# Attention mask added on VectorE instead of by a TensorE matmul, in a gated cross-attention and mixture-of-experts block

## The diff under test

The mask's row is loaded onto all 128 partitions and turned into -1e30 or 0 on all of them. The mask matmul goes; the score matmuls each start their own part of the bank. In front of the row maximum VectorE adds the mask to the first 64 columns of each of the four pairs in PSUM, and waits for its own addition before the maximum. GpSimd no longer clears the mask tile and the one-row matrix.

```diff
-        mask_u8 = sb("mask_u8", [1, 2, GT], U8)
+        mask_u8 = sb("mask_u8", [P, 2, GT], U8)
         mask_g = sb("mask_g", [P, 2, GB, S], BF16)
-        first_row = sb("first_row", [P, P], BF16)
...
-                sp.dma_start(mask_u8[:, p], mask[n * GB:(n + 1) * GB].rearrange("b s -> (b s)").unsqueeze(0)
+                sp.dma_start(mask_u8[:, p], mask[n * GB:(n + 1) * GB].rearrange("b s -> (b s)").partition_broadcast(P)
                              ).then_inc(in_tok[p], 16)
...
-            const(pool.memset(first_row[:], 0.0))
-            const(pool.memset(mask_g[:], 0.0))
             pool.wait_ge(const_step, count[0])
-            const(pool.memset(first_row[0:1], 1.0))
-            pool.sem_inc(mask_cleared, 1)
...
             def scores(g, p, u, i, early):
                 hf, b = divmod(i, GB)
                 if i == 0:
-                    pe.wait_ge(mask_ready, g + 1)
                     pe.wait_ge(xt_copied, g + 1)
...
                 s = sc_bank[i % 2][:].rearrange("p (j k) -> p j k", j=PAIRS)
-                pe.matmul(s[:, :, 0:S], first_row[:], mask_g[:, p, b:b + 1].broadcast_to((P, PAIRS, S)),
-                          start=True, stop=False, skip_group_check=True)
                 for j in range(PAIRS):
                     h = 2 * (PAIRS * hf + j)
                     mm = pe.matmul(s[:, j], flat(q[:, p, b, h:h + 2]), XT[:, p, b],
-                                   start=False, stop=j == PAIRS - 1, skip_group_check=True)
+                                   start=True, stop=True)
                 mm.then_inc(s_done, 1)
...
-                dve.tensor_scalar(mask_g[0:1, p].rearrange("a b s -> a (b s)"), mask_u8[:, p], MASKED, MASKED,
+                dve.tensor_scalar(mask_g[:, p].rearrange("a b s -> a (b s)"), mask_u8[:, p], MASKED, MASKED,
                                   ALU.mult, ALU.subtract).then_inc(mask_ready, 1)
...
-            def row_max(u, i, early):
+            def row_max(u, i, early, g, p):
+                if i % HALVES == 0:
+                    dve.wait_ge(mask_ready, g + 1)
                 dve.wait_ge(s_done, u + 1)
+                keys = sc_bank[i % 2][:].rearrange("p (j k) -> p j k", j=PAIRS)[:, :, 0:S]
+                dve.tensor_tensor(keys, keys, mask_g[:, p, i % GB:i % GB + 1].broadcast_to((P, PAIRS, S)), ALU.add
+                                  ).then_inc(s_masked, 1)
+                dve.wait_ge(s_masked, u + 1)
                 if not early:
                     dve.wait_ge(norm_done, u - 1)
                 dve.tensor_reduce(neg_max[:, i % 2], sc_bank[i % 2][:].rearrange("p (j k) -> p j k", j=PAIRS),
                                   AX_X, ALU.max, negate=True).then_inc(max_done, 1)
```

More of the change, by code:

```diff
@@ L222, in flamingo_block @@
         q_done, q_copied = sem("q_done"), sem("q_copied")
-        mask_cleared, mask_ready = sem("mask_cleared"), sem("mask_ready")
+        mask_ready, s_masked = sem("mask_ready"), sem("s_masked")
         s_done, max_done, exp_done = sem("s_done"), sem("max_done"), sem("exp_done")
@@ L1167, in _ @@
             ln_stats(0, 0, 1)
-            dve.wait_ge(mask_cleared, 1)
             group_mask(0, 0)
@@ L1290, in group @@
                     if not (not more and i == 7):
-                        row_max(u + 1, i + 1, start and i < 1)
+                        row_max(u + 1, i + 1, start and i < 1, g + i // 7, p if i < 7 else 1 - p)
                     if not (start and i < 2):
@@ L1316, in group @@
                         place(g - 2, p)
-            row_max(0, 0, True)
+            row_max(0, 0, True, 0, 0)
             schedule(dve, group)
```

## The computation

```python
xn = layer_norm(x, g1, b1)             # the context, 32 x 64 x 128
ln_lat = layer_norm(latents, g2, b2)   # x of the block, normalised, 32 x 64 x 128
q = ln_lat @ Wq
kv = jnp.concatenate([xn, ln_lat], axis=1) @ Wkv
...
weight = jnp.einsum('bhld,bhnd->bhln', q * scale, k * scale)
full_mask = jnp.concatenate([mask, jnp.ones((b, l), dtype=bool)], axis=1)
weight = jnp.where(full_mask[:, None, None, :], weight, neg)
weight = jax.nn.softmax(weight, axis=-1)
out = jnp.einsum('bhln,bhnd->bhld', weight, v)
...
x = x + tanh(g_xattn) * out @ Wout
x = x + tanh(g_ffn) * moe(layernorm(x))   # 8 experts, top 2, with a capacity
```

## The kernel as it stood

| | before |
|---|---|
| median of 3 runs | 451.06 us (447.06, 451.06, 451.15) |
| the profiled execution's own time | 449.29 us |
| its span in the profile | 447.5 us |
| busy in the span: TensorE, VectorE, ScalarE, GpSimd | 387.1, 289.7, 299.1, 224.5 us |
| busy in 140 to 180 us (40 us): TensorE, VectorE, ScalarE, GpSimd | 38.07, 30.21, 31.53, 22.36 us |
| the same in 60 to 100 us (40 us) | 36.07, 24.52, 30.48, 15.53 us |

### Profiler output for the unedited kernel

The page is one execution under the profiler, slowest core; times in us unless marked ns, Lnnn a source line. Parts: engine busy times, 40 slices in busy tenths (PEclk is TensorE's granted clock), DMA queues, the critical chain, the costliest instruction groups (busy, mean ns, idle before and its releaser), DMA issues.

```text
span 447.5 us, 8806 instructions
## 1 busy us (share of the span) xinstructions
PE 387.1 (87%) x2769; PEld 353.2 (79%) x2769; DVE 289.7 (65%) x806; ACT 299.1 (67%) x962; POOL 224.5 (50%) x294
## 2 busy tenths in 40 slices
PE   4699889989989989989989999896989999999820
PEld 3598669879979979978979988684889899999810
DVE  2515756658867767767767667778955565655447
ACT  3269868778778777777878777746755665566541
POOL 5413533623673573573484363454435666667640
PEclk9999989989989999999999999998799999999985
DMA  6991000003102102103003003026311111110076
GB/s 192 229 245 53 26 1 0 26 0 107 38 24 84 38 24 82 35 24 94 0 25 95 3 24 96 1 82 202 112 64 40 51 53 50 52 51 32 22 210 189
DMA packets 48293, 31.06 MB, mean 69 GB/s; under 512 B 3037, under 2 KB 45291, under 8 KB 48256
## 3 DMA queue, kind: packets, MB, share of 16 engines
q1 hardware_dynamic: 45648, 26.39, 22.1%
q0 software_dynamic: 2304, 4.20, 2.6%
q10 hardware_dynamic: 304, 0.01, 0.0%
HBM read 18.51 MB, written 12.62 MB: 70 GB/s over the span
## 4 chain that ended last, share of the span: by engine, by line
PE 51%; POOL 13%; DVE 13%; issue 12%; DMA 6%; ACT 2%; SPq 2%; POOLq 0%; DVEq 0%
PE sc L896 11%; PE pxb L815 10%; PE q L815 8%; PE yb L815 7%; PE tr L905 6%; POOL y_tokens L605 5%; DMA y_tokens<-ye,row_i 4%; DVE px L1142 3%; POOL probs L515 3%; POOL hid L595 2%; PE sc L892 2%; DVE neg_max L1188 1%; PE q L1016 1%; DMA y_pick<-y_tokens 1%; DVE ewt L1142 1%
## 5 line engine op out<-in xcount | busy, mean ns | idle before, releaser
L689 ACT ACTIVATE probs<-sc,neg_max 128x128 f32<-128x128 f32 x256 | 90.5, 366 | 41.6 <-DVE neg_max L1188 40.1
L515 POOL TENSOR_TENSOR probs<-probs,rsums 128x512 f32<-128x512 f32 x64 | 66.8, 1043 | 54.0 <-DVE rsums L1193 53.9
L896 PE MATMUL sc<-XT,q 128*128 128x128 f32 x512 | 70.3, 282 | 0.0
L815 PE MATMUL q<-lat_t,A 128*128 128x256 f32 x360 | 58.8, 301 | 11.4 <-DVE lat_t L1142 10.8
L1188 DVE TENSOR_REDUCE neg_max<-sc 128x4 f32<-128x512 f32 x64 | 44.2, 691 | 36.0 <-PE sc L896 26.5
L896 PEld LDWEIGHTS sc<-XT,q 128*128 128x128 f32 x512 | 65.9, 201 | 0.3
L815 PE MATMUL pxb<-probs_t,X 128*128 128x512 f32 x192 | 63.6, 441 | 2.5 <-DVE px L1142 2.3
L1142 DVE TENSOR_TENSOR probs_t<-tr,probs_t 128x512 fp32r<-128x512 f32 x64 | 43.9, 685 | 22.7 <-ACT probs_t L697 22.1
L815 PEld LDWEIGHTS q<-lat_t,A 128*128 128x128 f32 x360 | 48.0, 196 | 12.7 <-issue 7.9
L785 ACT ACTIVATE silu<-sc 128x320 f32<-128x320 f32 x64 | 28.0, 438 | 41.5 <-PE q L815 41.4
L815 PE MATMUL yb<-px,Bw 128*128 128x256 f32 x384 | 55.3, 285 | 0.2 <-DVE px L1142 0.2
(11 more groups left out here) (186 smaller groups left out, 743.7 us busy)
## 6 DMA issues: line engine op xcount, KB each, us to landing
x_slots<-empty SPq DMA_DIRECT2D x1, 2580.0 KB, 19.8
xe<-x_slots SPq DMA_DIRECT2D x8, 322.5 KB, 3.1
y_tokens<-empty SPq DMA_DIRECT2D x1, 2048.0 KB, 24.9
y_pick<-y_tokens SPq DMA_DIRECT2D x8, 256.0 KB, 4.9
ew_early<-in_L_ffn_wi_gate_dram SPq DMA_DIRECT2D x5, 256.0 KB, 2.7
ew_early<-in_L_ffn_wi_up_dram SPq DMA_DIRECT2D x5, 256.0 KB, 3.1
ew_early<-in_L_ffn_wo_dram SPq DMA_DIRECT2D x5, 256.0 KB, 3.6
tok<-in_ctx_dram SPq DMA_DIRECT2D x8, 128.0 KB
```

What stands on the lines that cost most here:

```text
L515: pool.tensor_tensor(probs[:, i % 2], probs[:, i % 2], rsums[:, i % 2].unsqueeze(2).broadcast_to((P, PAIRS, P)), ALU.mult).then_inc(norm_d ...
L689: act.activation(probs[:, r, j], sc_bank[r][:, j * P:(j + 1) * P], ACT.Exp, bias=neg_max[:, r, j:j + 1], accum_out=sums[:, r, j:j + 1]).th ...
L815: mm = pe.matmul(o, w(a), v(b), start=start and t == 0, stop=stop and t == 2, **kw)
L896: mm = pe.matmul(s[:, j], flat(q[:, p, b, h:h + 2]), XT[:, p, b], start=False, stop=j == PAIRS - 1, skip_group_check=True)
```

## A guess before measuring

TensorE was taken to bound most softmax units, with VectorE not far behind. The terms -6.8 + 6.5 + 2.5 + 2 = +4.2 us led to a forecast of 455 us, from 446 to 465.

## Timing with the edit

Slower: a run takes 2.5% more time than it did.

| | before | after |
|---|---|---|
| median | 449.57 us of 4 runs (447.06 to 451.15) | 457.04 us of 4 runs (456.94 to 460.77) |
| ratio | | 1.0249, 95% interval 1.0184 to 1.0315 |
| profiled execution: time, span | 449.29, 447.5 us | 457.07, 455.2 us |
| busy: TensorE, VectorE, ScalarE, GpSimd | 387.1, 289.7, 299.1, 224.5 us | 381.1, 314.7, 293.9, 223.4 us |
| start of the last row maximum | 289.2 us | 296.56 us |

The kernel became slower by 2.5% (1.8 to 3.2%). After the last row maximum both kernels need nearly the same, 158.3 and 158.7 us; the loss lies in the attention part.

What follows compares the result with a forecast made beforehand.

Steps and rivals of the forecast that it cites:

- TensorE's saving: Softmax units, about 40 to 290 us: dropping the mask matmul takes 6.8 us off TensorE, 0.11 us a unit.
- The step in front of the maximum: VectorE, before every row maximum: addition 0.41 us plus an estimated 0.1 us wait, 0.5 us each, 32 us in all.
- The addition's price: Softmax units: 6.5 us in 13 units without room, 2.5 us around GpSimd's normalisation, 2 us for circulating delays.
- Those units can take the addition if the scores come no later: VectorE waited for scores 25.8 us in 49 units, 0.5 us each; only the other 13 or so pay, 6.5 us.
- Delays go round between the two: ScalarE waits 38.7 us for the maximum, VectorE 21.5 and 17.8 us for ScalarE; returning delays add 2 us.
- The wider mask load and the shorter constants: Mask load and constants at the start: claimed to change nothing visible; no term in the sum.

## Looking back

### Why the prediction was right in direction and range, and where its sum was off

The prediction was 455 us, from 446 to 465, with "slower" the likeliest; measured were 457.04 us, and a ratio of 1.0249. It expected 4.2 us more; what the change costs at an equal clock is about 10.7 us. That 455 lies so near 457.04 is partly luck: it was added to a median of 451.06 us, and the ratio sets 457.04 beside some 446 us.

Below, a slot is the distance from the start of one unit's row maximum to that of the next. "57 slots" are all of them but the second of groups 1 to 6, in which TensorE's clock is sometimes halved; a plain slot is one in which VectorE has nothing but the unit's own work, here the one before the 63rd maximum. A ring is a chain of steps on several engines that comes back to its first step one unit later, so a slot can't be shorter than it. Two run through the row maximum. One goes over ScalarE: maximum, exponentials, rounding of the transposed probabilities, VectorE's rest of them (what the rounding lost), next maximum. The other goes over TensorE: maximum, VectorE's rest of the mixed tile (probabilities times tokens), the next mixing, the next scores, next maximum.

The main cause: the addition takes 0.46 us of VectorE in each of 64 units, where both rings pass, so about half of these 29 us reaches the end. With no mask at all the 57 slots took 213.8 us, with the addition 227.2 us, so the addition cost 13.4 us there and about 6 x 0.45 us in the other six, 16 us in all. The matmul that it replaces was worth 5.5 us: with it removed alone the kernel took 441.16 us against 448.02 us on the same chip, a ratio of 0.987 (0.975 to 0.999).

- TensorE's saving was put at 6.8 us, the matmul's whole share of the chain. It was 5.5 us. Right in kind, a little too large.
- The step in front of the maximum was put at 0.5 us a unit. It was 0.46 us, 0.43 of it the addition and 0.03 the wait for it, which had been estimated at 0.1. Right in sum.
- The addition's price was put at 6.5 + 2.5 + 2 = 11 us and measured 16 us, and this is the step that failed: "Those units can take the addition if the scores come no later", said of the 49 units in which VectorE waited 0.5 us for the scores. The mean hid the spread. Of the 25.8 us, 9.9 stood in the second slots of groups 1 to 6, where TensorE itself is held up; the other 43 waits were 0.37 us at the mean, less than the 0.46 us of the addition. And part of the wait was spent twice: without the mask matmul the scores come sooner, which is how its 6.8 us were to be gained, and with the matmul alone removed those 43 waits, 15.9 us in all, were down to 29 with 9.9 us. After the change 7.3 us in 14 units were left, 4.8 of them in the second slots.
- The waits that stayed gave no room at all. In the plain slot of before the maximum followed VectorE's own work without a wait for the scores; VectorE's idle time stood in front of the reciprocal and the rest of the probabilities, 0.97 and 0.30 us, for ScalarE, which had started from VectorE's maximum. A wait that hangs on the engine's own earlier work comes later as that work does: with the addition both waits were 0.97 and 0.30 us again, and the slot went from 3.43 to 3.80 us. In slots that were longer than both rings before, VectorE's wait for the scores was real room, and the addition cost less: 3.59 us became 3.80, 4.15 became 4.21, and the slots behind the one with routing even fell from 4.16 to 3.83 us.
- "Delays go round between the two", ScalarE and VectorE, was right and too small at 2 us. The ring over ScalarE is 3.80 us long after the change, and the one over TensorE 0.04 us shorter at most. With the addition moved to the mixed tile, so that it stood in the ring over TensorE alone, the plain slot was 3.77 us and the kernel took 455.91 us, hardly less than the change's 457.04.
- How much was place and how much load: with an operation of 0.41 us in place of the addition, behind the rest of the mixed tile and in neither ring, the plain slot was 3.34 us, as without a mask, and the 57 slots took 222.0 us. So roughly 8 of the 13.4 us come with the load on VectorE even there, in the slots with its other work for the tokens, routing above all, where it has hardly a break (3.63 us became 4.04), and the other 5 us come from standing in front of the maximum. The operation was a little shorter than the addition, so this split is an estimate.
- The wider mask load and the shorter constants were said to change nothing. The first maximum began at 32.24 us against 31.95 us, later by less than the addition in front of it; without any mask it began at 32.27 us.

By the Trainium skill, "Perfetto Trace Analysis", section Identifying the Most-Contended Engine, the engine with the highest occupancy is the one to work on first, where TensorE is judged by its share of peak matmul work and by the busy share of its weight loads. By the weight loads that was TensorE here, with 79% against 67% for ScalarE and 65% for VectorE. The trace agrees as far as the relief goes: without the matmul the kernel gained 5.5 us. But TensorE was relieved of 6.0 us of busy time and VectorE charged with 25.0 us, and an engine that is busy for 65% of the span still had slots in which it had hardly a break.

The profiled pair shows only 7.4 us at the last maximum, since TensorE's clock fell to 1.2 GHz in five groups before and in three after, and each fall cost about 1.4 to 1.7 us. What makes it fall in one group and not in the next was not tried.

### What to carry to other kernels

Before idle time of an engine is counted as room, look at single waits and not at their mean, and take off what the other half of the change will use of them. Then follow the wait back: if what it waits for was itself released by this engine one step earlier, the idle time is part of a ring and moves along with whatever is added. Add up the starts around each ring that a new operation would enter, and compare with the slot; and look at the slots with the most other work one by one, for there the load counts wherever the operation stands. To price an exchange between two engines, run the half that only takes away: here it showed a gain of 5.5 us and a price of 16 us behind a loss of 11.

### What the runs showed of the hardware

- An addition on VectorE in place in PSUM took 0.430 us for 128x256 and 0.232 us for 128x64: 0.198 us for 192 more columns, 1.03 ns a column, and 0.17 us that don't depend on the size. Cutting work to a quarter cut the time only to a little over half.
- An addition with both operands in SBUF took 0.55 us at the median for 128x384, and 1.34 us when it started 0.11 us behind a GpSimd operation of 1.04 us; it ended 0.41 us after GpSimd did. A reduction with one operand in SBUF, at the same place in the order, kept to 0.407 to 0.414 us all 64 times, though 32 of them met GpSimd at work, one of them 0.11 us behind the same operation. The Trainium skill, "SBUF — State Buffer", section Who interferes with whom, says that a VectorE instruction with two SBUF inputs contends with a GpSimd instruction that reads SBUF, and that one with a single SBUF input outside the 2-port modes does not. By that rule, the traces agree on both.
